# Later turns of the maxima, an earlier combination, and another schedule for the reads of w2's mean

### What does this kernel compute?

```python
x = feat_patch                                   # (8, 2048, 2048)
xn = layernorm(x)
s = selective-scan branch(xn)                    # inner width 96, 16 states, + residual
def weight_quant(w):
    scale = 1.0 / clip(mean(abs(w)), EPS)        # one mean over the whole matrix
    return clip(round(w * scale), -1, 1) / scale
def act_quant(x):
    scale = 127.0 / clip(max(abs(x), axis=-1), EPS)   # one maximum a row
    return clip(round(x * scale), -128, 127) / scale
def bitlinear(x, w): return act_quant(x) @ weight_quant(w).T
h = silu(bitlinear(xn, w1)) * bitlinear(xn, w3)  # hidden width 5632
g = silu(bitlinear(h, w2))
out = x + s * g
```

### What does the change do?

Five edits. In the schedule of pieces: eight of w2's 44 mean pieces are put behind units 2, 5, 8, ..., 23 after the change from w1 to w3, and the other 36 are spread at 12 instead of 15 (14) a block over the next three blocks.

```diff
+_m2 = [("m", "2", k, 0) for k in range(NK2)]
 for _i in range(24):
     _put(AFTER[U2B + 1 + 3 * _i], _q3.pop(0))
+    if _i < 8:
+        _put(AFTER[U2B + 2 + 3 * _i], _m2.pop(0))
 assert not _q1 and not _q3 and not _m3
-_m2 = [("m", "2", k, 0) for k in range(NK2)]
...
         if _hb < EARLY + 3:
-            if _m2 and _t < 15:
+            if _m2 and _t < 15 and _t % 5 != 2:
                 _put(_w, _m2.pop(0))
```

```diff
-            if kind == "a" and hb == NHB - 1 and t in (5, 9, 13):
+            if kind == "a" and hb == NHB - 1 and t in (6, 11, 15):
                 max_turn(t // 4 - 1)
-            if kind == "b" and hb == NHB - 1 and t in (6, 10, 14):
-                row_turn(t // 4 - 1)
+            if kind == "b" and hb == NHB - 1 and t in (8, 12):
+                row_turn(t // 4 - 2)
...
             product(B, A(q, 0, 1), MB21)
             if q == 0:
-                max_turn(3)
+                row_turn(2)
                 pe.wait_ge(s_t2, KH // 2)
...
             product(Y, A(q, 0, 0), MT2, first=False)
             if q == 0:
+                max_turn(3)
                 pe.wait_ge(s_t1, KH // 2)
```

```diff
-                    if t in (5, 9, 13):
+                    if t in (6, 11, 15):
                         h_scale(t // 4 - 1)
...
             if q == 0:
                 ...
                 h_scale(3)
                 for o in t4[2:]:
                     t4_sum(o)
+                quants(2)
+            else:
+                quants(6)
+            combine(q, W_22, P7, ps[q % 2], 1, W_P5)
             quants(6)
-            combine(q, W_22, P7, ps[q % 2], 1, W_P5)
             final(4 * q)
```

```diff
                 if hb == NHB - 1 and t in (5, 9, 13):
                     max_out(t // 4 - 1)
-                if hb == NHB - 1 and t in (7, 11, 15):
-                    row_out(t // 4 - 1)
+                if hb == NHB - 1 and t in (9, 13):
+                    row_out(t // 4 - 2)
...
+            copy_out(q, P1, ps[q % 2], 0, 0)
             if q == 0:
+                row_out(2)
                 max_out(3)
-            copy_out(q, P1, ps[q % 2], 0, 0)
             casts(2)
```

### What does the profiler show before the change?

How to read it: one execution, slowest core, us unless ns; L and a number is a source line. 1 busy time by engine, 2 the same in 40 slices (tenths; PEclk the granted TensorE clock), 3 DMA queues, 4 the chain that set the end, 5 groups by cost and what they waited for, 6 DMA issues and landing times.

```text
span 2071.1 us, 28176 instructions; the slowest of 8 cores (2040.8 to 2071.1 us)
## 1 busy us (share of the span) xinstructions
PE 1968.9 (95%) x9244; PEld 955.1 (46%) x9358; DVE 1454.6 (70%) x1673; ACT 994.2 (48%) x988; POOL 470.3 (23%) x445
## 2 busy tenths in 40 slices
PE   3778999999999999999999999999999999999998
PEld 3776344444444444444444444444444444444443
DVE  6998224225899887766774666688987876787785
ACT  3987666564222225566664545552343433344351
POOL 0003001000233334333420776282011011111101
PEclk8887789999999999999999999999999999999999
DMA  9999989995899997899997898984475758857561
GB/s 305 335 339 325 305 261 314 319 317 208 253 290 290 277 288 238 270 289 306 298 305 253 280 340 269 324 283 146 153 249 180 249 189 265 280 189 246 186 218 61
DMA packets 155116, 543.26 MB, mean 262 GB/s; under 512 B 22364, under 2 KB 67420, under 8 KB 118908
## 3 DMA queue, kind: packets, MB, share of 16 engines
q1 hardware_dynamic: 57212, 371.92, 55.4%
q0 software_dynamic: 29152, 85.63, 13.5%
q10 hardware_dynamic: 68608, 83.91, 11.7%
HBM read 445.82 MB, written 95.55 MB: 261 GB/s over the span
## 4 chain that ended last, share of the span: by engine, by line
PE 61%; DMA 12%; DVE 11%; DVEq 6%; issue 5%; ACT 4%; SPq 1%; ACTq 1%; POOLq 0%
PE ps L883 33%; PE ps L933 25%; DVEq L1297 4%; DMA stg<-w2B 4%; DMA stg<-w1B 4%; DMA at<-a_scr 3%; PE ps L996 2%; DVE ps L1303 2%; DVE at L1348 2%; DVE at L1296 1%; ACT stg L1430 1%; DVE wq L1126 1%; DVEq L1346 1%; DVE stg L1157 1%; ACT stg L1434 1%
## 5 line engine op out<-in xcount | busy, mean ns | idle before, releaser
L883 PE MATMUL ps<-qx,wq 128*128 128x512 bf16 x5518 | 1231.8, 383 | 21.7 <-DVE at L1296 7.8
L883 PEld LDWEIGHTS ps<-qx,wq 128*128 128x128 fp8e4 x5632 | 554.1, 99 | 698.2 <-issue 77.5
L1434 ACT ACTIVATE stg<-stg,th 128x2048 int16<-128x2048 f32 x132 | 261.8, 1994 | 165.9 <-DVE ps L1305 49.5
L1552 ACT ACTIVATE at<-at,th 128x512 f32<-128x512 f32 x176 | 126.2, 717 | 321.1 <-DVE at L1281 317.1
L1296 DVE TENSOR_TENSOR at<-ps,at 128x512 f32<-128x512 f32 x176 | 120.9, 687 | 192.1 <-ACT at L1552 127.7
L1430 ACT ACTIVATE stg<-stg 128x2048 f32<-128x2048 f32 x117 | 222.9, 1909 | 50.2 <-DMA stg<-w2B 23.5
L933 PE MATMUL ps<-at,qx 128*128 128x512 fp8e4 x1056 | 235.8, 379 | 1.9 <-ACT qx L1450 1.9
L1281 DVE TENSOR_TENSOR at<-ps,at 128x512 f32<-128x512 f32 x128 | 87.9, 688 | 196.8 <-PE ps L883 125.3
L1157 DVE TENSOR_TENSOR stg<-stg,ev 128x1536 int16<-128x1536 f32 (+1 forms) x120 | 191.8, 1622 | 38.6 <-DMA stg<-h_scr 36.9
L933 PEld LDWEIGHTS ps<-at,qx 128*128 128x128 f16 x1056 | 103.2, 98 | 132.2 <-issue 11.5
L1126 DVE TENSOR_SCALAR wq<-stg 128x2048 fp8e4<-128x2048 int16 x88 | 125.8, 1430 | 8.8 <-ACT stg L1434 8.8
(11 more groups left out here) (172 smaller groups left out, 1974.8 us busy)
## 6 DMA issues: line engine op xcount, KB each, us to landing
stg<-w2B SPq DMA_DIRECT2D x88, 1024.0 KB, 11.5
stg<-w1B SPq DMA_DIRECT2D x84, 1024.0 KB, 13.6
stg<-w3B SPq DMA_DIRECT2D x81, 1024.0 KB, 11.4
stg<-h_scr SPq DMA_DIRECT2D x60, 768.0 KB, 6.1
h_scr<-at ACTq DMA_DIRECT2D x176, 256.0 KB, 9.7
stg<-h_scr SPq DMA_DIRECT2D x60, 640.0 KB, 5.7
at<-bc_scr POOLq DMA_DIRECT2D x64, 384.0 KB, 9.0
a_scr<-at ACTq DMA_DIRECT2D x72, 256.0 KB, 17.5
```

The costliest lines, as they stand in the source:

```text
L883: return pe.matmul(bank(u)[:], wq_s((m, hb))[:, j:j + 128], qx[:, o:o + 512], start=(c == 0), stop=(c == NCC - 1))
L1434: sc.activation(stgi(p), stg_s(p), AF.Copy, scale=wscale(PIECES[p][1])).then_inc(s_pc, 1)
L1552: sc.activation(gs(g), gs(g), AF.Silu, scale=winv("1")).then_inc(s_ea, 1)
```

### What were the times without the change?

| | |
|---|---|
| time, median of 3 runs | 2076.39 us (2069.49 to 2084.51) |
| profiled execution, its own time | 2072.63 us |
| its span, slowest core (6) | 2071.1 us |
| spans of the 8 cores | 2040.8 to 2071.1 us |
| granted TensorE clock, cores 0 to 3 / 4 to 7 (median) | 0.985 / 0.972 |
| TensorE busy | 1968.9 us (95%) |
| VectorE busy | 1454.6 us (70%) |
| ScalarE busy | 994.2 us (48%) |
| GpSimd busy | 470.3 us (23%) |
| DMA, mean | 262 GB/s |

### What happened to the run time?

The edit cost 0.56% of the run time.

The kernel became slower: 2085.26 us against 2080.78 us (medians of 20 runs each), ratio 1.0056 with a 95% interval of 1.0041 to 1.0072, some 12 us. The ratio leaves out the runs in which half of the chip or all of it ran at a lower clock, and the medians contain them, so the two differ. The profiled execution of the changed kernel took 2084.45 us, its slowest core (2) 2082.9 us.

The account below looks back on a forecast made before the run. TensorE, 95% busy, was taken as the bound, so only its short idle could be won: 1.4 (turns) + 3.3 (combination) + 2.0 (mean of w2) = 6.7 us, about 2070 us against 2076.4; range 2059 to 2082 us.

Parts of the forecast that it names:

- w2's mean: Unit loop: twelve pieces per block instead of fifteen, eight moved where TensorE loses almost nothing; 2 of 7.8 us won.
- The turns: Transposes of the maxima, L906, moved from unit 5 to 6: 5.3 us of waits go, only about 1.4 us arrive.
- The combination: L1199, before the first pair's last product: moved ahead of four quantizations of h, its wait of 3.3 us goes.
- the second product: Product with w2: the 1.9 us wait before it is the same debt as the maxima's transposes, not counted.
- The strongest way to the other side: Behind the w1-to-w3 change: eight more megabytes fill DMA, gate reloads late, TensorE stalls 15 us, about 2085 us; no separate chance.

### Why was the prediction wrong?

The main cause of the outcome: eight pieces of w2 of 1 MB each were put into the stretch behind the change from w1 to w3. There the "b" units run, the products with w3. Measured at VectorE's products, the first 32 of them took 137.3 us instead of 113.2 us; with the eight pieces left out and all else as changed they took 113.7 us, and the kernel was 0.40% faster than before instead of 0.56% slower.

**The step that failed** was the one on w2's mean: the eight pieces "go to a stretch where TensorE loses almost nothing, 29.84 of 30 us", with 2 us of gain for the whole schedule. TensorE's busy time told of no loss yet; it did not tell how near the loss was. What bounded the stretch was a round trip: each of eight slots in SBUF sends h out to HBM and fetches the next gate (the stored SiLU of the first product) within eight units (27.6 us). Before, the two transfers took 7.6 and 8.6 us and 7.1 us of the turn were slack. With the eight pieces they took 13.9 and 13.5 us, the turn 35.8 us, and VectorE, then TensorE, waited for the reload. The DMA share of 0.90 was read and named in the prediction, and passed over; the kernel before moved 281 GB/s in the stretch, the one after 293 GB/s, so 8 MB more had little to go into. In place of the 2 us of gain TensorE lost 21.5 us over the 80 "b" units.

**What of it was what.** With reads of 256 instead of 2048 columns the 32 units took 125.8 us and the kernel was 0.15% slower than before. With ScalarE's passes over the eight pieces cut to 64 columns and all bytes kept they took 135.7 us: the passes are next to nothing. With both cut they took 126.1 us, and the kernel was 0.06% slower; without the pieces they took 113.7 us. So the bytes are about half of the loss: 0.41 to 0.50 of the 0.96% that lie between the whole change and the kernel without the eight pieces, with about 0.3% of uncertainty in each ratio. By TensorE's own marks, in one trace each, they are 12 to 13.5 of the 21.5 us. The other part, 8 to 11 us, comes with their place in the order of the five staging slots, through which w3's pieces must pass too. Whether that is the shorter read-ahead or the bunch of loads that follows was not told apart; loads of w3 in plain pairs, with nothing of w2 among them, cost nothing (114.2 us). With both cut the mean DMA share was no higher than before, 0.88 against 0.90, which is why a mean share does not show this part.

**Where TensorE's time went, and the granted clock.** From the end of the first to the end of the 33rd "b" unit TensorE took 129.1 us instead of 110.5 us on the average core. Idle time grew from 0.1 to 13.6 us. The granted clock fell behind waits from 2.4 to 1.2 GHz for short stretches, 9.4 us on the average core, in which half of the work, 4.7 us, was lost. The two make 18.2 of the 18.6 us. The rest of the 24.1 us, 5.5 us, is no time of TensorE's: VectorE was 8.4 us behind it at the end of the stretch instead of 2.9 us, and made that up later. Two stretches of core 2 after, 560 to 600 us and 600 to 640 us (busy us and instructions of PE, PEld, DVE, ACT, POOL, then granted clock, DMA share, GB/s):

```profile
560.00:600.00 40.00, 32.00 (x136) 13.66 (x138) 30.15 (x36) 14.20 (x11) 8.91 (x6) 0.96 0.98 293
600.00:640.00 40.00, 32.69 (x140) 14.01 (x142) 27.58 (x35) 10.20 (x7) 9.69 (x6) 0.96 0.96 295
```

and of core 6 before:

```profile
560.00:600.00 40.00, 39.79 (x183) 18.09 (x185) 37.64 (x47) 10.20 (x6) 11.90 (x8) 1.00 0.91 291
600.00:640.00 40.00, 39.79 (x183) 18.14 (x186) 35.71 (x45) 8.30 (x5) 13.26 (x9) 1.00 0.98 306
```

In the same 80 us the traces have 276 matmuls instead of 366. The second stretch had nearly the same DMA share in both, 0.98 and 0.96, and TensorE idled 7 us only in one of them.

**The rest of that step**, twelve instead of fifteen pieces of w2 per block in the three later blocks, was counted at 2.0 us. At VectorE's marks the three blocks went from 332.5 to 329.1 us, but 2.1 of these 3.4 us are VectorE's lag made up; TensorE took 333.5 us instead of 334.8 us. Two other kernels with fifteen pieces a block took 334.9 and 333.1 us, so a gain of about 1 us is likely and not clear of the variation.

**The turns.** That the 5.3 us of waits before the transposes of the maxima would go was right, and so was that VectorE sets the pace in the last block and TensorE gives most of the gain back. How it gives it back was missed: the prediction looked for it ahead of the third product with w2, where the wait did grow from 0.7 to 2.1 us, but most of it came as a new wait of 5.0 us before the maxima of the second group of row tiles are spread, for a scaling that now stands two row tiles later on an engine that is already behind. Of the 5.3 us, 1.4 us had been counted.

**The combination.** Its wait of 3.3 us went, and 3.3 us were counted. Turns and combination were never run apart, so what each is worth is not shown. Both together were forecast at 4.7 us. With them alone the time from the last block's start to the end fell by 4.7 us in the profiled execution, and the kernel was 0.33% faster (0.05% to 0.61%). TensorE's waits add up to much the same: 10.5 us went (5.3, 3.3, and 1.9 before the second product), 6.4 us came. That the sum held is in part luck, since it had neither the new wait of 5.0 us nor the 1.9 us that went.

**The strongest way to the other side** was named as it happened: more megabytes fill DMA, the reloads of the gate come late, TensorE stalls for 15 us, 2085 us. TensorE's idle grew by 13.5 us in the stretch. That the measured median, 2085.26 us, is the figure named is luck: the figure was counted as 9 us above 2076.4 us, and the change cost some 12 us. The range ended at 2082 us, below this rival's own price. What spoke for it was in the trace of the kernel before: a median of 8.1 us for each reload and 8.3 us for each store, and only 27.6 us for the round.

The Trainium skill's "DMA: Bandwidth & Descriptors", section "Issuing engines are not separate DMA queues", says that transfers started by the scalar, sync or gpsimd engine run on the same 16 DMA engines and interleave. The trace agrees: the extra reads were issued by SyncE, and the reloads issued by ScalarE went from 8.1 to 12.6 us. The Trainium skill's "Perfetto Trace Analysis", section "Identifying the Most-Contended Engine", calls DMA occupancy misleading, since there are 16 engines. The share fits that here: with the small reads it was 0.88, below the 0.90 of the kernel before, and TensorE still lost 8.0 us over the 80 units.

### What carries over to other kernels?

Before moving traffic into a stretch where the main engine seems to lose nothing, find the buffers that are stored and refilled there, and add up one slot's turn: compute, store, wait, reload, slack. The slack, here 7.1 us of 28.1 us, is what can be spent, and all the transfers under way get slower together. Pieces put into a shared staging ring take slots from the others, and here they cost 8 to 11 us even when they carried hardly a byte; so change the order of a shared ring and its bytes apart and measure each. When a change has two parts, run each alone: here one gave 0.33% and the other took 0.87%. And time a stage by marks of the engine that sets the kernel's time: at VectorE's marks this stage lost 24.1 us, at TensorE's 18.6 us.

### What did the runs show of the hardware?

- Transfers of 256 KB slowed down together with the stream of 1 MB loads, and much more than the rate grew: from 281 to 293 GB/s (4%) in the stage, stores went from 7.6 to 13.9 us and reloads from 8.6 to 13.5 us, single reloads up to 27.1 us. Line of the reloads after, 500 to 640 us:

```profile
DMA to landing us min/median/max: 3.1/12.6/27.1
```

- A late transfer can cost twice: the wait, and then a stretch at half clock. Each of the eight cores had two or three such stretches of 3.4 or 6.8 us between 550 and 617 us after the change, and none there before it. Not every wait was followed by one: with the small reads, TensorE waited 4.0 and 5.0 us in all for VectorE's "b" product on two cores and kept the full clock.
